# Second attention: score units in two bursts of two, values in two groups of two key tiles

### Which function is being tuned?

```python
QKV = inputs @ Wqkv_w.T + Wqkv_b
scores = einsum('bhqd,bhkd->bhqk', Q, K) / sqrt(64)
scores = scores + mask                     # causal: -inf above the diagonal
m = max(scores, axis=-1)
z = exp(scores - m)
S = z / (sum(z, axis=-1) + ghost)
A = einsum('bhqk,bhkd->bhqd', S, V)
out = A.reshape(b, s, 16 * 64) @ Wo_w.T + Wo_b
```

### What does the change do?

On TensorE the score units are issued as 0, 1 and 2, 3, each pair back to back; key tiles 0 and 1 of the values follow in the first half of the step and 2 and 3 in the second, now ahead of the last turn of the second head. On VectorE the maxima of units 0 and 1 stand together, and the maxima of unit 3 ahead of the copy of the second head's second turned unit. On ScalarE each copy of a turned unit moves behind the exponentials of unit 1 and unit 2.

```diff
@@ -1218,6 +1218,7 @@
                 ahead = p + 1 == PAIRS and b + 1 < B
 
                 scores(n, 0)
+                scores(n, 1)
                 if following:
                     project(n + 1, 0, 7, c.qb_ps)
                 if ahead:
@@ -1225,10 +1226,9 @@
                 if n >= 2:
                     turn(n - 2, 0, 0)
                     turn(n - 2, 0, 1)
-
-                scores(n, 1)
                 if n >= 3:
                     times_values(n - 3, 0)
+                    times_values(n - 3, 1)
                 if n >= 2:
                     turn(n - 2, 0, 2)
                 if following:
@@ -1239,21 +1239,18 @@
                     project(n + 1, 0, 7, c.qb_ps)
 
                 scores(n, 2)
+                scores(n, 3)
                 if n >= 2:
                     turn(n - 2, 1, 0)
                     turn(n - 2, 1, 1)
-                if n >= 3:
-                    times_values(n - 3, 1)
                 if ahead:
                     pe.wait_ge(c.qb_lo, n + 2)
                     project(n + 1, 1, 7, c.kb_ps)
-
-                scores(n, 3)
-                if n >= 2:
-                    turn(n - 2, 1, 2)
                 if n >= 3:
                     times_values(n - 3, 2)
                     times_values(n - 3, 3)
+                if n >= 2:
+                    turn(n - 2, 1, 2)
                 if p in VALUE_STEPS:
                     for v in (0, 1):
                         project_values(n, values_before(n) + v)
@@ -1378,17 +1375,15 @@
                 ahead = p + 1 == PAIRS and b + 1 < B
 
                 maxima(n, 0)
+                maxima(n, 1)
                 if n >= 1:
                     reciprocals(n - 1)
                 if following:
                     low(n + 1, 0, c.qb_hi, c.qb_lo)
+                if ahead:
+                    input_low(b + 1)
                 if n >= 2:
                     copy_turned(n - 2, 0, 1)
-                if ahead:
-                    input_low(b + 1)
-
-                maxima(n, 1)
-                if n >= 2:
                     copy_turned(n - 2, 0, 2)
                 if p + 2 == PAIRS and b + 1 < B:
                     dve.wait_ge(c.f_added, B)
@@ -1399,12 +1394,11 @@
                     low(n + 1, 1, c.kb_hi, c.kb_lo)
                 if ahead:
                     low(n + 1, 0, c.qb_hi, c.qb_lo)
+                maxima(n, 3)
                 if n >= 2:
                     copy_turned(n - 2, 1, 1)
-
                 if ahead:
                     low(n + 1, 1, c.kb_hi, c.kb_lo)
-                maxima(n, 3)
                 if n >= 2:
                     copy_turned(n - 2, 1, 2)
                 if p + 2 == PAIRS and b + 1 < B:
@@ -1495,16 +1489,16 @@
                     high(n + 1, 0, c.qb_ps, c.qb_hi)
                 if ahead:
                     input_high(b + 1)
+                exponentials(n, 1)
                 if n >= 2:
                     copy_turned(n - 2, 0)
-                exponentials(n, 1)
                 if following:
                     high(n + 1, 1, c.kb_ps, c.kb_hi)
                 if ahead:
                     high(n + 1, 0, c.qb_ps, c.qb_hi)
+                exponentials(n, 2)
                 if n >= 2:
                     copy_turned(n - 2, 1)
-                exponentials(n, 2)
                 if ahead:
                     high(n + 1, 1, c.kb_ps, c.kb_hi)
                 exponentials(n, 3)
```

### What did one profiled run look like?

One profiled execution on the slowest core, in us unless ns is written; L12 is line 12 of the kernel. 1 busy time (PEld: TensorE's weight loads), 2 busy tenths in 40 slices (PEclk: granted clock), 3 DMA queues, 4 the chain that ended last, 5 costly groups with the idle time before them and its releaser, 6 DMA issues. The chain is left out here.

```text
span 692.7 us, 11898 instructions
## 1 busy us (share of the span) xinstructions
PE 627.6 (91%) x4032; PEld 361.5 (52%) x4032; DVE 502.0 (72%) x1365; ACT 423.2 (61%) x1037; POOL 294.7 (43%) x294
## 2 busy tenths in 40 slices
PE   3889999999998875789999999999999999999794
PEld 2433444434433334456656675556675566765473
DVE  4778888888898445587787857877658787577644
ACT  2048878888887752466666646666547667466321
POOL 5565784563520201055455325545235635244300
PEclk9559999999999987799999999999999999999897
DMA  8000000000000000000000000000000000000011
GB/s 268 13 1 1 1 1 2 0 1 1 1 1 1 1 0 1 0 1 1 1 1 2 0 2 1 1 1 1 1 1 2 1 1 1 1 1 1 0 31 31
DMA packets 8204, 6.68 MB, mean 10 GB/s; under 512 B 1232, under 2 KB 7632, under 8 KB 8016
## 3 DMA queue, kind: packets, MB, share of 16 engines
q1 hardware_dynamic: 7568, 5.85, 2.8%
q10 hardware_dynamic: 576, 0.07, 0.1%
HBM read 4.87 MB, written 1.05 MB: 9 GB/s over the span
## 5 line engine op out<-in xcount | busy, mean ns | idle before, releaser
L1547 POOL TENSOR_TENSOR probs<-probs,inv_b 128x256 f32<-128x256 f32 (+3 forms) x128 | 156.9, 1258 | 196.5 <-DVE inv_b L1352 196.5
L1466 ACT ACTIVATE probs<-ps,neg_max_b 128x128 f32<-128x128 f32 (+3 forms) x256 | 132.8, 525 | 124.9 <-DVE neg_max_b L1333 124.9
L791 DVE TENSOR_REDUCE neg_max<-ps 128x1 f32<-128x512 f32 x256 | 162.9, 685 | 25.6 <-PE ps L626 22.4
L912 ACT ACTIVATE probs<-ps 128x512 f32<-128x512 f32 x256 | 140.9, 613 | 36.6 <-PE ps L633 36.3
L1333 DVE CUSTOM_DVE_ANT_0 ps<-ps,causal_mask 128x128 f32<-128x128 f32 (+3 forms) x256 | 120.7, 513 | 23.0 <-PE ps L1148 22.5
L1173 PE MATMUL ps<-ident,probs 128*128 128x128 f32 x640 | 96.6, 281 | 1.2 <-ACT probs L1473 0.9
L1148 PE MATMUL ps<-stack 64*128 64x128 f32 (+3 forms) x768 | 95.8, 357 | 1.7 <-DVE stack L1320 1.7
L1173 PEld LDWEIGHTS ps<-ident,probs 128*128 128x128 f32 x640 | 70.0, 141 | 48.9 <-ACT probs L1473 24.9
L1187 PE MATMUL ps<-probs,v_b 128*64 128x256 f32 (+3 forms) x512 | 91.0, 459 | 1.6 <-issue 1.3
L626 PE MATMUL ps<-stack,q_stack 32*128 32x512 f32 x256 | 77.0, 529 | 9.0 <-DVE neg_max L791 7.2
L1148 PEld LDWEIGHTS ps<-stack 64*128 64x128 f32 x768 | 59.0, 190 | 46.5 <-issue 37.7
(11 more groups left out here) (136 smaller groups left out, 894.4 us busy)
## 6 DMA issues: line engine op xcount, KB each, us to landing
v_b<-in_wb SPq DMA_DIRECT2D x1, 1536.0 KB, 8.7
x_res<-in_x SPq DMA_DIRECT2D x4, 256.0 KB, 5.1
out<-x_res SPq DMA_DIRECT2D x4, 256.0 KB, 2.5
bvb<-in_bvb SPq DMA_DIRECT2D x1, 512.0 KB, 6.1
wob<-in_wob SPq DMA_DIRECT2D x1, 512.0 KB, 7.1
probs<-in_wka SPq DMA_DIRECT2D x1, 256.0 KB, 3.5
probs<-in_wqa SPq DMA_DIRECT2D x1, 256.0 KB, 3.8
ident<-in_ident ACTq DMA_DIRECT2D x1, 64.0 KB, 2.9
```

Source lines behind the costliest of these rows:

```text
L791: dve.tensor_reduce(c.neg_max[:, s % 2, j + a, qt:qt + 1], ps[:, n_bank(("N", s, i, a)), :], AX_X, ALU.max, negate=True).then_inc(c.n_free, 1)
L912: act.activation(probs(j + a, kt), ps[:, t_bank(("T", n, a)), :], ACT.Exp, scale=SCALE_A)\
L1466: act.activation(p_at(n, a)[:, ROW_AT[i]:ROW_AT[i] + w], ps[:, 2 * (i % 2) + a, 0:w], ACT.Exp, scale=-1.0, bias=c.neg_max_b[:, h, i:i + 1] ...
L1547: pool.tensor_tensor(p_rows(n, i), p_rows(n, i), c.inv_b[:, :, i:i + 1].broadcast_to([P, 2, w]), ALU.mult).then_inc(c.p_normal, 1)
```

### How long did it take before?

| | |
|---|---|
| time, median of 3 | 692.44 us |
| the profiled execution, time | 694.45 us |
| the profiled execution, span | 692.7 us |
| PE busy | 627.6 us (91%) |
| DVE busy | 502.0 us (72%) |
| ACT busy | 423.2 us (61%) |
| POOL busy | 294.7 us (43%) |
| PE busy from 320 to 340 / 420 to 440 / 620 to 640 us | 20.00 / 20.00 / 19.09 us |

### Faster or slower?

The edit cost 1.9% of the run time.

The changed kernel takes 707.21 us (median of 4 runs, 706.26 to 708.2) against 693.38 us of the kernel before (median of 4): a ratio of 1.0194, with a 95% interval from 1.0169 to 1.0219. It is slower by 13.8 us. The profiled executions have spans of 706.4 and 692.7 us, a difference of 13.7 us.

The account below looks back on a forecast made before the run. TensorE's queue was taken to bound the second attention. Savings of 16 us against 21 for ScalarE's copies and 10 for late exponentials gave some +15, taken as +10 for overlap: 702 us, range 689 to 713.

Parts of the forecast that it names:

- 21 us for ScalarE's copies: ScalarE's copy (0.60 us) behind two exponentials delays each head's last turn: 0.15 us head one, 0.5 head two, every pair.
- TensorE's queue sets the pace: Second attention: TensorE's queue runs without a gap the other engines could fill, and every other engine idles.
- Change-overs saved: TensorE's queue: two changes from scores to full-height operations and one around values go, 0.5 us per pair, 16 over 32.
- Late exponentials: Last exponential ends 4.74 us after the third unit's load; next pair's second unit stalls 0.7 us in about 13 pairs.
- The strongest way to the other side: Change-overs worth more and copies just in time, so only 13 stalls of 0.7 stand against 16 us: 686 us.

### Why was the prediction right, and where it was wrong?

The forecast was 702 us, slower, in a range from 689 to 713; 707.2 us was measured. Direction and range held. That the sum came near was in part luck: one of its terms, 21 us for ScalarE's copies, was far more than these copies cost by themselves in the changed kernel, and the largest loss, that of the steps with value projections or the output product waiting for VectorE, was not in it.

The main cause of the measured 13.8 us: the change moves TensorE's work (key tile 1 of the values) from the second half of a step into the first. The first half gets longer for it. The second half cannot get shorter by as much in the steps that end in value projections or the output product, as with the bursts of scores VectorE sets its length. From the scores of unit 2 on, VectorE has the maxima of units 2 and 3, the low part of k and two copies to do, and the value projections and the output product need the banks that these copies empty. In a step with value projections TensorE waits 0.81 us for that. A step 1 (the second of a batch, which ends in value projections) took 4.87 us up to the first load of unit 2 and 6.20 from there before the change, and 5.68 and 5.96 after it; with the tile put back into the second half, and the bursts kept, this half still took 5.95 us. With the two maxima of unit 3 taken over 128 instead of 512 columns, which takes work from VectorE alone, the second half fell to 5.35 us and the kernel took 693.5 us, as much as the kernel before; what the same cut would give in the kernel before was not measured.

ScalarE's late copies are the second part of the cause, hidden behind the first. Moving the tile back alone gave 708.3 us, because the first half then waited for ScalarE's copy behind the exponentials, for as long as the tile had taken; putting ScalarE's copies back alone gave 705.3 us, because the tile still filled the first half and the second half did not get shorter; with both put back, and the bursts of scores kept, the kernel took 686.3 us.

Point by point:

- **TensorE's queue sets the pace.** Right for the kernel before and in the main after it: the busy time of TensorE fell by 9.3 us, and the kernel became slower by what its queue then waited. But in the second half of a step with value projections the pace is VectorE's.
- **Change-overs saved, 0.5 us for each pair of heads.** Right in kind and somewhat small. The changed kernel goes from the first load of units 0 and 1 to the projection in 0.88 us (431.99 to 432.87), where the two bursts took 0.49 + 0.56 before; from unit 2 to the turns in 1.41 us (426.04 to 427.45) against 0.72 + 0.89; two tiles of values in 1.65 against 1.01 + 0.79; and from the last turn to what follows it is 0.28 us without a wait where that is a value projection, against 0.48 to the values before. That is 0.17 + 0.20 + 0.15 + 0.20 = 0.72 us in a step with value projections, about 0.5 in the others. The Trainium skill, page "TensorEngine Tiling (Array Packing)", section "Key Properties", says that a change of tiling mode drains the engine. The traces agree as far as they show it: behind the burst of units 2 and 3 the weight loads idle 0.36 us before the first full-height load, and putting bursts side by side saved 0.17 and 0.20 us.
- **Late exponentials, which hold the next pair's unit 1.** The length was right, the count and what follows from it were not. 4.74 us were forecast from the load of unit 2 to the last exponential and 4.73 measured; the stall was forecast as 0.7 us, and unit 1 is loaded 0.70 us later than where nothing holds it (1.03 us behind unit 0 against 0.33). But it was forecast for about 13 pairs with another 0.6 us behind each, 10 us in all; of the steps without value projections or output product only the two last of a batch got longer, by 0.65 and 0.31 us, at most 4 us over four batches.
- **ScalarE's copies behind two exponentials, 0.15 and 0.5 us in every pair, 21 us.** This is the step that failed. In a step with value projections the changed kernel loses 0.20 us to the first (the last turn of head one comes 1.85 us behind the values, against 1.65 with the copies put back) and 0.13 to the second (0.93 us from the values to the last turn of head two, against 0.80). The copies put back alone took 1.9 us off the kernel's time and 0.96 us off each of the second and third batches; what they save in the second half goes into the wait for VectorE. The second wait was overrated: the values stand ahead of that turn and fill most of it. Only with the tile back in the second half are these copies worth 22.0 us (708.3 to 686.3), nearly all in the first half (5.68 to 4.78 us in a step 1). The forecast of 21 us is near that, but it was not worked out for it: the prediction put the wait of head one at 0.15 us.
- **What was missing.** The prediction took value projections and output products as time that fills a stall. They are what stalled: 2.37 of the 3.27 us that the second and the third batch lose are in the five steps that have them. The trace of the kernel before had the sizes for it: maxima of two units, low part and two copies are some 4 us of VectorE in one stretch (426.87 to 430.80 in the changed kernel), and TensorE, which leaves a tile out of that stretch, comes to its projection sooner and waits.
- **"The strongest way to the other side: 686 us".** The measured kernel did not go there, and that the kernel with the tile and ScalarE's copies put back took 686.3 us does not bear it out, as that is another kernel: it keeps a stall of 0.30 us in a step with value projections, and step 6 is 0.14 us longer than before the change. What it shows is that the bursts of scores, freed of the two waits, are a gain of 7.1 us.

### What carries over to other kernels?

When an engine's queue is bound, a reordering that shortens one stretch of it has to be checked against every other engine's work in that same stretch, and not only against the dependency that it touches. Here TensorE's second half of a step could not get shorter than VectorE's list between its first input and the banks it gives back, so work moved out of it was not saved there and was paid for in the first half. Cut the step at such points and compare the halves before and after: the step as a whole shows a loss, the halves show where. Two waits can hide each other: undoing one of two edits here gave 1.9 or -1.1 us, undoing both 20.9; an edit whose undoing alone does nothing is not thereby cleared.

### What was not expected of the hardware?

In the kernel before with key tile 1 of the values moved to the first half, TensorE's granted clock fell in one of the three steps 7, which have the next batch's layer norm in them. Stretches of that step; the columns are the busy time of each engine (with the instructions that ran), the granted clock, the share of DMA and GB/s:

```profile
core 0: us, PE busy (x) PEld busy (x) DVE busy (x) ACT busy (x) POOL busy (x), PEclk, DMA share, GB/s
...
446.40:447.20 0.80, 0.76 (x3) 0.41 (x3) 0.80 (x4) 0.15 (x2) 0.00 (x0) 1.00 0.00 0
...
449.20:450.60 1.40, 1.40 (x6) 0.53 (x6) 1.25 (x4) 0.73 (x3) 1.40 (x2) 0.50 0.00 0
...
452.20:456.00 3.80, 2.87 (x20) 1.97 (x20) 2.54 (x7) 2.09 (x5) 1.95 (x2) 1.00 0.01 4
```

TensorE's weight loads had idled for 1.29 us ahead of 446.44 with the clock at 1.00 (2.4 GHz); between 449.20 and 450.60 it was granted 0.50 (1.2 GHz), and eight matmuls of values took 2.83 us, where 1.72 us are usual. The step took 14.15 us. The two other steps 7 idled as long at the same place (1.30 us each) at an unchanged clock and took 12.7 us; the kernel before idled 0.89 to 0.92 us there and kept its clock. The changed kernel with VectorE's copy put back ahead of the maxima of unit 3 had such a fall once too: the granted clock was 0.57 on average between 548 and 552 us, and its weight loads had idled 1.09 us ahead of 547.30. What decides between the steps that fall and those that don't isn't shown by these runs.
